# The batch's pieces of work on the second scratch bank: from a pair's last slot to the next pair's first, with queries ahead of keys

**Profiler page.** How to read it: one execution, slowest core, us unless ns; L and a number is a source line. 1 busy time by engine, 2 the same in 40 slices (tenths; PEclk the granted TensorE clock), 3 DMA queues, 4 the chain that set the end, 5 groups by cost and what they waited for, 6 DMA issues and landing times.

```text
span 1204.7 us, 19448 instructions
## 1 busy us (share of the span) xinstructions
PE 1060.9 (88%) x5881; PEld 560.9 (47%) x5882; DVE 751.5 (62%) x1406; ACT 581.6 (48%) x839; POOL 749.1 (62%) x598
## 2 busy tenths in 40 slices
PE   2799999999999999999999999999999951577772
PEld 1354554555554555554555555545544421345542
DVE  1477666667766766576667676766676324366774
ACT  3255555664566456645665565456545511122221
POOL 5246666685766587658765775668576744255555
PEclk9999999999999999999999999999999975799997
DMA  3112223222322232223222222322234251222221
GB/s 122 35 45 67 60 58 78 54 55 63 90 54 59 63 103 55 56 62 98 54 55 72 81 55 54 83 73 61 54 108 111 59 164 68 75 63 68 64 68 31
DMA packets 80757, 84.42 MB, mean 70 GB/s; under 512 B 36874, under 2 KB 59278, under 8 KB 80544
## 3 DMA queue, kind: packets, MB, share of 16 engines
q1 hardware_dynamic: 76864, 73.28, 24.2%
q0 software_dynamic: 3808, 10.05, 2.2%
HBM read 38.69 MB, written 11.49 MB: 42 GB/s over the span
## 4 chain that ended last, share of the span: by engine, by line
PE 74%; DVE 9%; ACT 4%; issue 4%; POOL 3%; DMA 2%; DVEq 2%; SPq 1%; POOLq 0%; ACTq 0%
PE bank L1108 19%; PE st_ps L1091 9%; PE bank L1132 5%; PE bank L1123 5%; PE mx_ps L1068 5%; PE st_ps L1093 5%; PE st_ps L1097 5%; PE st_ps L1095 5%; PE bank L1034 2%; PE bank L1036 2%; PE bank L1035 2%; PE bank L1060 2%; PE bank L1080 2%; DVEq L334 1%; ACT probs L702 1%
## 5 line engine op out<-in xcount | busy, mean ns | idle before, releaser
L862 DVE TENSOR_REDUCE mxp<-mx_ps 128x2 f32<-128x1024 f32 x256 | 312.9, 1222 | 266.3 <-PE mx_ps L1068 265.8
L538 POOL TENSOR_TENSOR psums<-probs 128x1024 f32<-128x1024 f32 x128 | 311.8, 2436 | 194.4 <-PE bank L1123 163.0
L702 ACT ACTIVATE probs<-st_ps 128x1024 f32<-128x1024 f32 x256 | 262.0, 1024 | 291.4 <-PE st_ps L1097 291.3
L1108 PE MATMUL bank<-probs,vals 128*64 128x512 f32 x1024 | 247.9, 605 | 0.0
L533 POOL TENSOR_TENSOR qk<-rope_c,rope_w 128x1024 f32<-128x1024 f32 x64 | 152.2, 2379 | 26.6 <-DMA rope_w<-rope_s 26.6
L1091 PE MATMUL st_ps<-qk_hi,qk_lo 64*128 64x512 f32 x512 | 128.1, 497 | 8.9 <-ACT probs L702 8.9
L545 POOL TENSOR_TENSOR onorm<-osb,rden 128x512 f32<-128x512 f32 x64 | 84.5, 1321 | 63.0 <-PE bank L1132 55.7
L1091 PEld LDWEIGHTS st_ps<-qk_hi,qk_lo 64*128 64x128 f32 x512 | 47.8, 183 | 150.0 <-issue 135.1
L849 DVE TENSOR_TENSOR rope_s<-bank,cs 128x512 f32<-128x512 f32 x128 | 87.8, 686 | 43.4 <-PE bank L1036 43.3
L1108 PEld LDWEIGHTS bank<-probs,vals 128*64 128x64 f32 x1024 | 62.1, 136 | 111.6 <-issue 108.6
L1068 PE MATMUL mx_ps<-qk_hi 64*128 64x512 f32 x512 | 104.2, 401 | 6.6 <-DVE mxp L862 5.4
(11 more groups left out here) (163 smaller groups left out, 1525.8 us busy)
## 6 DMA issues: line engine op xcount, KB each, us to landing
rope_w<-rope_s SPq DMA_DIRECT2D x256, 128.0 KB, 2.3
rden<-rden_row SPq DMA_DIRECT2D x128, 128.0 KB, 2.9
rest_in<-rows SPq DMA_DIRECT2D x39, 130.0 KB, 2.1
xh_in<-rows SPq DMA_DIRECT2D x39, 64.0 KB, 1.8
xraw<-in_x SPq DMA_DIRECT2D x8, 256.0 KB, 3.0
xq<-in_x SPq DMA_DIRECT2D x8, 256.0 KB, 3.1
vals<-in_w1t SPq DMA_DIRECT2D x8, 256.0 KB, 3.0
w2s<-in_w2t SPq DMA_DIRECT2D x8, 256.0 KB, 3.2
```

Of the source, the lines that this page charges most:

```text
L538: g.tensor_tensor(psums[:, half, :, :], probs[:, n % 2, 2 * half, :, :], probs[:, n % 2, 2 * half + 1, :, :], ALU.add).then_inc(pool_sum, 1)
L702: a.activation(probs[:, n % 2, kt, :, :], st_ps[:, :, :], ACT.Exp, scale=SCALE).then_inc(exp_done, 1)
L862: v.tensor_reduce(mxp[:, j % 2, qt, 0:P:DH], mx_ps[:, :, :], AX.X, ALU.max).then_inc(max_read, 1)
L1108: ins = t_.matmul(o_ps[halves(h), :], vals[:, b % 2, kt, c0:c0 + DH], probs[:, n % 2, kt, h, :], start=(kt == 0), stop=(kt == KT - 1))
```

**Timings so far.**

- time, median of 3 runs: 1209.01 us (1205.0 to 1210.24)
- the profiled execution's own time: 1206.53 us
- its span: 1204.7 us
- TensorE (PE) busy: 1060.9 us, 88%
- VectorE (DVE) busy: 751.5 us, 62%
- ScalarE (ACT) busy: 581.6 us, 48%
- GpSimd (POOL) busy: 749.1 us, 62%
- granted TensorE clock, mean: 0.964

**Reference program.**

```python
x = x + layernorm(attention(layernorm(x)))          # x: 8 batches x 512 tokens x 128, 16 heads of 64, rotary q and k
x = x + layernorm(experts(layernorm(x)))

# attention
q, k, v = split(layernorm(x) * gamma + beta) @ w_qkv  # q, k rotated, but for token 0
out = (softmax(q @ k.T * 64 ** -0.5) @ v) @ w_out

# experts: each token goes to the one of 8 experts with the largest affinity
aff = xs @ centroids.T
e = argmax(aff); alpha = sigmoid(aff[e])
y = xs + relu((layernorm(xs) * g[e] + b[e]) @ w1[e].T + b1[e]) @ w2[e].T + b2[e]
out = alpha * y + (1 - alpha) * xs
```

**Modification.** A piece that TensorE issued in slot 3 of pair n is now issued in slot 0 of pair n + 1, ahead of the output projection. Its copies on ScalarE (x, o, xs) and VectorE (aff, rank) move with it. In slot 0 the queries are projected and read ahead of the keys, and the counts that others wait for are changed to match. On VectorE `choose` and `place` run in slot 1 of the pairs after, and the copies of the affinities and the ranks are functions of their own ahead of them.

```diff
@@ -755,8 +755,13 @@
                 live = 0 <= n < PAIRS
                 if live:
                     exps(n, 0)
+                if q == 4 and 0 <= b - 1 < B:
+                    copy_a(b - 1)
                 if q == 5 and 1 <= b + 2 < B:
+                    turn_x(b + 2)
                     high_x(b + 2)
+                if q == 7 and 0 <= b - 1 < B:
+                    copy_xs(b - 1)
                 if 0 <= n + 2 < PAIRS:
                     round_qk(n + 2)
                 if live:
@@ -768,7 +773,7 @@
                     copy_out(b - 1)
                 if q == 6 and 0 <= b - 1 < B:
                     norm_s(b - 1)
-                if q == 0 and 0 <= b - 2 < B:
+                if q == 1 and 0 <= b - 2 < B:
                     exp_alpha(b - 2)
                 if live:
                     exps(n, 2)
@@ -782,12 +787,6 @@
                     norm_h(b - 1)
                 if live:
                     exps(n, 3)
-                if q == 6 and 0 <= b - 1 < B:
-                    copy_xs(b - 1)
-                if q == 3 and 0 <= b - 1 < B:
-                    copy_a(b - 1)
-                if q == 4 and 1 <= b + 2 < B:
-                    turn_x(b + 2)
                 if q == 3 and 0 <= b and b + 2 < B:
                     norm_x(b + 2)
 
@@ -842,7 +841,7 @@
                 stats_of([pay[:, t, X1:X1 + D] for t in range(KT)], st6, mv, q_v, 4 * KT * b + 2 * KT)
 
             def rope_products(j, t):
-                dve.wait_ge(qk_proj, 2 * j + 2 - t)
+                dve.wait_ge(qk_proj, 2 * j + 1 + t)
                 ge(dve, rope_added, j - 1)
                 ge(dve, swap_in, 64 * j)
                 ps = (scr0, scr1)[t]
@@ -874,10 +873,16 @@
             def under(ap, n):
                 return ap.rearrange("p (o e) -> p o e", o=1).to_broadcast([P, n, ap.shape[-1]])
 
-            def choose(b):
-
+            def copy_aff(b):
                 dve.wait_ge(aff_mm, b + 1)
                 v.tensor_copy(af[:, :, :], scr1[:, 0:KT * E].rearrange("p (t e) -> p t e", e=E)).then_inc(aff_read, 1)
+
+            def copy_rank(b):
+                dve.wait_ge(rank_mm, b + 1)
+                v.tensor_copy(rk[:, :, :], scr1[:, 0:(KT + 1) * E].rearrange("p (t e) -> p t e", e=E)).then_inc(rank_read, 1)
+
+            def choose(b):
+
                 dve.wait_ge(aff_read, b + 1)
                 v.tensor_reduce(am[:, :], af[:, :, :], AX.X, ALU.max).then_inc(q_mx, 1)
                 dve.wait_ge(q_mx, b + 1)
@@ -894,8 +899,6 @@
                 link(v.reciprocal(pay[:, :, ALPHA], posf[:, :]))
                 v.tensor_scalar(pay[:, :, REST], pay[:, :, ALPHA], -1.0, 1.0, ALU.mult, ALU.add)
                 v.tensor_copy(pay[:, :, TOKEN:TOKEN + 2], over(token[:, KT * b:KT * b + KT], 2))
-                dve.wait_ge(rank_mm, b + 1)
-                v.tensor_copy(rk[:, :, :], scr1[:, 0:(KT + 1) * E].rearrange("p (t e) -> p t e", e=E)).then_inc(rank_read, 1)
                 dve.wait_ge(rank_read, b + 1)
                 link(v.tensor_tensor(ra[:, :, :], rk[:, 0:KT, :], under(base[:, :], KT), ALU.add))
                 v.tensor_tensor(base[:, :], base[:, :], rk[:, KT, :], ALU.add)
@@ -915,9 +918,13 @@
                 for kt in range(KT):
                     if max_of(KT * n + kt):
                         maxima(*max_of(KT * n + kt))
+                    if kt == 0 and q == 0 and 0 <= b - 2 < B:
+                        copy_aff(b - 2)
+                    if kt == 0 and q == 1 and 0 <= b - 2 < B:
+                        copy_rank(b - 2)
                     if kt == 0 and 0 <= n + LEAD < PAIRS:
+                        rope_products(n + LEAD, 0)
                         rope_products(n + LEAD, 1)
-                        rope_products(n + LEAD, 0)
                     if kt == 1 and 0 <= n - 2 < PAIRS:
                         recip(n - 2)
                     if kt == 1 and 0 <= n + 1 < PAIRS:
@@ -928,9 +935,9 @@
                         stats_a(b - 1)
                     if kt == 1 and q == 5 and 0 <= b - 1 < B:
                         stats_s(b - 1)
-                    if kt == 3 and q == 7 and 0 <= b - 1 < B:
-                        choose(b - 1)
-                    if kt == 3 and q == 0 and 0 <= b - 2 < B:
+                    if kt == 1 and q == 0 and 0 <= b - 2 < B:
+                        choose(b - 2)
+                    if kt == 1 and q == 1 and 0 <= b - 2 < B:
                         place(b - 2)
 
 
@@ -1039,13 +1046,13 @@
                 j = n + LEAD
                 pe.wait_ge(p_lo, j // NP + 1)
                 pe.wait_ge(s_wlo, j % NP // 2 + 1)
-                ge(pe, rope_read, 4 * j)
+                ge(pe, rope_read, 4 * j - 2)
                 ge(pe, v_read, v_made(n))
                 project(scr0, j, 0)
 
             def project_k(n):
                 j = n + LEAD
-                ge(pe, rope_read, 4 * j - 2)
+                ge(pe, rope_read, 4 * j)
                 ge(pe, mask_done, clamp(n + 1, PAIRS))
                 extra_read(n)
                 project(scr1, j, 1)
@@ -1054,7 +1061,7 @@
                 b, half, t = G // 8, G % 8 // KT, G % KT
                 pe.wait_ge(p_lo, b + 1)
                 pe.wait_ge(s_vlo, half + 1)
-                ge(pe, rope_read, min(4 * (n + LEAD) + 4, 4 * PAIRS))
+                ge(pe, rope_read, min(4 * (n + LEAD) + 2, 4 * PAIRS))
                 ge(pe, v_read, G)
                 toks, cols = slice(t * P, (t + 1) * P), slice(half * N, (half + 1) * N)
                 t_.matmul(scr0[:, :], xt_hi[:, b % 2, toks], wv_all[:, 1, cols], start=True, stop=False)
@@ -1072,7 +1079,7 @@
             def turn_max(n):
                 j = n + 1
                 pe.wait_ge(max_read, 4 * j + 4)
-                ge(pe, rope_read, min(4 * (n + LEAD) + 2, 4 * PAIRS))
+                ge(pe, rope_read, min(4 * (n + LEAD) + 4, 4 * PAIRS))
                 extra_read(n)
                 ge(pe, mask_done, j)
                 ge(pe, den_copied, n)
@@ -1164,6 +1171,22 @@
             pe.wait_ge(s_wo, 16)
             pe.wait_ge(s_cts, 16)
 
+            def extra_step(n, kind, b):
+                ge(pe, mask_done, clamp(n + 2, PAIRS))
+                ge(pe, den_copied, clamp(n, PAIRS))
+                ge(pe, rope_read, min(4 * (n + LEAD) + 4, 4 * PAIRS))
+                extra_read(n)
+                if kind == "x":
+                    turn_x(b)
+                if kind == "o":
+                    turn_out(b)
+                if kind == "xs":
+                    turn_xs(b)
+                if kind == "aff":
+                    affinities(b)
+                if kind == "rank":
+                    ranks(b)
+
             for n in range(FIRST_PAIR, LAST_PAIR):
                 for kt in range(KT):
                     s = KT * n + kt
@@ -1172,32 +1195,18 @@
                     if max_of(s):
                         max_scores(*max_of(s))
                     if kt == 0:
+                        if extra(n - 1):
+                            extra_step(n - 1, *extra(n - 1))
                         if 0 <= n - 4 < PAIRS:
                             project_out(n - 4)
                         if 0 <= n + LEAD < PAIRS:
+                            project_q(n)
                             project_k(n)
-                            project_q(n)
                     if kt == 2:
                         for G in v_groups(n):
                             project_v(n, G)
                         if 0 <= n + 1 < PAIRS:
                             turn_max(n)
-                    if kt == 3 and extra(n):
-                        kind, b = extra(n)
-                        ge(pe, mask_done, clamp(n + 2, PAIRS))
-                        ge(pe, den_copied, clamp(n, PAIRS))
-                        ge(pe, rope_read, min(4 * (n + LEAD) + 2, 4 * PAIRS))
-                        extra_read(n)
-                        if kind == "x":
-                            turn_x(b)
-                        if kind == "o":
-                            turn_out(b)
-                        if kind == "xs":
-                            turn_xs(b)
-                        if kind == "aff":
-                            affinities(b)
-                        if kind == "rank":
-                            ranks(b)
                     if kt % 2:
                         for i in (s - 3, s - 2):
                             if 0 <= i < KT * PAIRS:
```

**After the run.** The edit cost 7.3% of the run time.

The kernel after takes 1296.7 us (median of 4 runs, 1295.97 to 1297.28) against 1209.01 us before: a ratio of 1.0731, 95% interval 1.0705 to 1.0757. It is 7% slower, some 88 us. The profiled execution has a span of 1295.5 us, 90.8 us more than before.

The account below looks back on a forecast made before the run. The prediction took TensorE to bound the attention stage, with its matmuls unchanged. Its terms, 0 + 2 + 0.8 - 1.5, summed to about +1 us, giving 1210 us, range 1203 to 1216.

Parts of the forecast that it names:

- what can move are the waits around: TensorE in attention: the 39 moved pieces keep their full price; only waits around them can change.
- having room, 70.77 of 100 us: Attention, 500 to 600 us: VectorE has 70.77 us of work while TensorE is busy for all 100 us.
- The strongest way to slower: Second bank, slot 0: cover fails, TensorE waits out 39 copies of 0.59 us, 23 us, 1232 us; slower by over 0.5%: 0.14.
- Waits of 0.2 us at the scores after a moved piece: Slot end without the piece: TensorE comes some 0.2 us early and waits, 8 to 16 times, 2 to 3 us at most.
- the tail: Serial work after the last pair: four small VectorE operations now run after the ranks' copy, about 0.2 us each, 0.8 us.
- At the start: First pairs: the value projection is released by queries read first, which may give back 1 to 2 us.

**Why the prediction was wrong.**

**The main cause.** The prediction expected 1210 us, as good as no change; 1296.7 us was measured. The cause is a part of the change that it never priced: in attention `choose` and `place`, VectorE's small operations for the choice of experts and of the rows, moved from slot 3 to slot 1 of a pair of heads (a slot is a quarter of a pair's work). With this part alone, put into the kernel before, the time was 1301.41 us; with GpSimd's operations around them cut to 8 of 512 columns and all else as changed, it was 1204.19 us, and the same cut in the kernel before gave 1207.56 us, so that it gains nothing by itself. In slot 1 GpSimd works almost without a pause (three operations from 420.32 to 427.58 us), and a VectorE operation of 0.19 us on two operands in SBUF then lasts until GpSimd's ends, 2.27 us. `choose` took 7.32 instead of 2.65 us and the row maxima of slot 2 stood behind it; in the next pair they stood behind `place`. TensorE waited some 4.9 and 5.4 us there in six of the eight batches, 67.8 us for the maxima in all, where it was 5.4 before.

**The step that failed.** The prediction said that "what can move are the waits around" TensorE's pieces and their copies, and it counted VectorE as having room, 70.77 of 100 us. So it put the new place of `choose` and `place` in attention at nothing, without a reason, and priced only some of their small operations after the last pair. The waits that grew were TensorE's on VectorE's reads of the maxima, by 62.4 us. The share was an average, and what counts is the one slot: which reads stand behind the moved work in the engine's order, and what the neighbour does at that time. Both could be read before: in the kernel before, the first operation of `choose` in slot 3 took 1.76 us beside GpSimd's sum, and the next ones 0.19 us once it had ended.

**The price of a wait.** TensorE's busy time rose by 22.6 us for the same 5881 matmuls. After a wait of 4.87 us the granted clock was 0.50, which is 1.2 GHz, and eight matmuls took 3.68 us instead of 1.94. The waits on the maxima (62.4 us more), the longer busy time (22.6) and the waits on the exponentials (2.1) make 87.1 of the 90.8 us that the span grew by.

**The strongest way to slower** was named as TensorE waiting out each piece's copy, 39 times 0.59 us, 1232 us. That didn't happen: a copy ended at 268.46 us, and the keys that needed the bank came at 269.12, behind the output projection and the queries, and in most of attention (100 to 1050 us) TensorE waited for nothing but the maxima and the exponentials. The direction was right in this one sentence, the mechanism not.

**The terms that were priced.** Waits of 0.2 us at the scores after a moved piece were expected, 2 to 3 us in all: rows show 0.19 and 0.20 us, and the sum of these waits rose from 8.9 to 11.0 us (it stayed at 8.8 us with `choose` and `place` moved alone, without the pieces). Up to 0.8 us were expected in the tail: it grew by 0.44 us, from 4.98 to 5.42. At the start 1 to 2 us were expected back: the transposed maxima of the first pair begin at 55.80 instead of 58.00 us, a little more than that. With GpSimd's work cut, the kernel after stands at 0.9974 of before and the kernel before with the same cut at 1.0009, so these terms together cost nothing and came out near their prices.

**Why the operations last so long.** VectorE's operations, 0.19 us elsewhere, ended at 425.10 and 427.62 us here, just behind GpSimd's. The Trainium skill, "SBUF — State Buffer", section "SBUF: two separate sides", calls the port pair of VectorE and GpSimd "an exclusive lock, not a bandwidth split", held for the whole instruction, and names a VectorE operation with two SBUF inputs among those that need it against a GpSimd operation that reads SBUF. The traces here agree: VectorE's 0.19 us operations ended 0.04 to 0.06 us after GpSimd's at 425.04 and 427.58 us.

**What stays open.** With `choose` and `place` back in slot 3 but the rest as changed the kernel took 1228.84 us, 1.8% over before. In its trace the span is 21.0 us longer, and 20.0 us of new waits stand behind operations that were held up: six on the maxima behind VectorE's subtraction of the low halves, which took 5.05 to 5.22 us there instead of 1.19, and six of the ranks for `choose`, whose first operation took 2.00 to 2.16 us and which now ends just ahead of them. With the scatter besides moved behind GpSimd's other work of its pair, the subtraction took 3.4 us and the kernel 1223.08 us. That this remainder is the same hold-up is read from the rows; no run took it away whole, so it is likely and not shown to the end.

**What to carry to other kernels.**

Where work moves to another place in an engine's order, price the place: list what stands behind it there, and what GpSimd does in that stretch. A chain of small VectorE operations on SBUF operands belongs where GpSimd pauses; where GpSimd runs back to back, count each operation that is held up at the length of GpSimd's (here 2.3 us for 0.19). To put first what TensorE waits for is the other way out, which no run here tried. A busy share of 70% says nothing on either, and a wait like the one of 4.87 us on TensorE also costs the time at half clock behind it.

**What the runs showed of the hardware.**

- The hold-up doesn't show as a wait: the held operation counts as busy. VectorE's busy time rose from 751.5 to 794.3 us with the same 1406 instructions, and it is the mean of an operation that tells: the second of `choose`'s held ones went from 0.19 to 1.99 us, over the seven executions ahead of the last batch's.
- Not every operation is held. The maxima, which read PSUM, took 1.23 us beside GpSimd's additions (at 280.25 us before the change) as with GpSimd idle (at 435.63 us after it), and a reciprocal of one SBUF operand took 0.18 us in the midst of an addition (at 445.92 us after, GpSimd from 445.82 to 448.18). But one operand isn't enough to go by: the `tensor_scalar` right behind it, also with one SBUF operand, took 2.08 us (from 446.13), against 0.17 us before the change.
- A waiting operation need not come next: with `choose` and `place` back in slot 3, a subtraction that began at 318.00 us, beside a part of GpSimd's scatter (317.51 to 318.47), let two more GpSimd operations pass, which began at 318.50 and 319.74, and took 5.22 us.
